# Reordering VectorE's weight sums and ScalarE's norms in a two-layer macaron transformer kernel with plain down projections

### Which function is being tuned?

```python
def ffn(x, w_gate, w_up, w_down):        # 3072 hidden, int32 weights / 127
    gate = einsum('bsd,hd->bsh', x, w_gate / 127)
    up   = einsum('bsd,hd->bsh', x, w_up / 127)
    return einsum('bsh,dh->bsd', silu(gate) * up, w_down / 127)

# layer 0: causal linear attention with 16 heads; layer 1: softmax attention, one head
x = x + 0.5 * ffn0(layernorm(x))
x = x + attn0(layernorm(x))
x = x + 0.5 * ffn0(layernorm(x))
x = x + 0.5 * ffn1(layernorm(x))
x = x + attn1(layernorm(x))
x = x + 0.5 * ffn1(layernorm(x))
```

### What does the change do?

No operation is added or taken away. On VectorE, the five sums of each weight set and the sums of x are given to other slots, and those beside the plain down projections move beside the quads; in the last group of f = 3 the sums of hidden blocks (`dve_h`) shift by one place. On ScalarE, where a plain down tile of the last group is followed by a quad, the norms of that tile and of the one before it (`late`) are no longer issued ahead of the quad: one stands between the seeds and the first Silu, the other between the first and the second Silu.

```diff
--- before.py
+++ after.py
@@ -906,15 +906,22 @@
             e.wait_ge(S[("a_ss", "v_hs")[n % 2]], k + 1)
         e.activation(SS[:, x:x + 512], pr[:, 0:512], AF.Copy, scale=scale).then_inc(S["a_c5"], 1)
 
-    def act_quad(e, w):
+    def act_quad(e, w, late):
+
         n, k = EI[w], QUAD[w[1:]]
         act_seed(e, w, 0, 1.0)
         act_seed(e, w, 1, 1.0)
+        if late:
+            act_rs(e, late - 1)
+            act_apply(e, late - 1)
         e.wait_ge(S["p_c"], n + 1)
         if k:
             e.wait_ge(S["v_hs"], k)
         e.activation(u(TMPS, 1024), lane_pair(w)[:, 0:1024], AF.Silu,
                      scale=INV127).then_inc(S["a_sc"], 1)
+        if late:
+            act_rs(e, late)
+            act_apply(e, late)
         e.wait_ge(S["v_gs"], k + 1)
         e.wait_ge(S["v_hc"], k + 1)
         e.activation(u(TMPS, 1024), SS[:, SXG:SXG + 1024], AF.Silu,
@@ -927,9 +934,11 @@
                 if i:
                     act_xev(e, i - 1, 6 + (i - 1) % 2)
             act_xev(e, 3, 7)
+        late = None
         for j, w in enumerate(RUNS[r]):
             if w[0] == "Q":
-                act_quad(e, w)
+                act_quad(e, w, late)
+                late = None
             elif w[0] == "S":
                 act_seed(e, w, 0, S_DOWN)
             elif w[0] == "U":
@@ -950,6 +959,9 @@
             elif w[0] == "P" and w[2] == 3:
                 f, g, i = w[1:]
                 n = 16 * NORMS[f] + i
+                if RUNS[r][j + 1:j + 2] and RUNS[r][j + 1][0] == "Q":
+                    late = n
+                    continue
                 if RUNS[r][j - 1] == ("P", f, g, i - 1) and (f or i <= 13):
                     act_rs(e, n - 1)
                     act_apply(e, n - 1)
@@ -1222,78 +1234,90 @@
     def dve_beside_quad(e, f, g, q, p, slot):
 
 
-        h = (f, g, q, p - 1) if p else half_before(f, g, q) + (2,)
-        h = seven(*h[:3]) and not (g == 0 and q == 0 and p == 0)
         hq = (f, g, q, p - 1) if p else half_before(f, g, q) + (2,)
-        if h and slot == 0:
-            dve_h(e, *hq, 0)
-        elif h and slot == 1:
-            dve_h(e, *hq, 1)
-            dve_h(e, *hq, 2)
-            dve_h(e, *hq, 3)
-        five = ((0,), (1, 2, 3), (), (4,))[slot]
-        if g == 0 and f != 2:
-            for j in five:
-                if p < 2:
-                    dve_w(e, f, 0, p + 1, j)
-                else:
-                    dve_w(e, f, 1, 0, j)
-            if f == 0 and p < 2 and slot == 3:
-                dve_x(e, 0, 0, 3 + p)
-            return
-        three = ((), (0,), (1,), (2,))[slot]
-        if q == 0 and p == 0:
-            if f == 2 and g == 0:
-                for j in five:
-                    dve_w(e, 2, 0, 1, j)
-            else:
-                for j in three:
-                    dve_w(e, f, g, 1, j)
+        if seven(*hq[:3]) and not (g == 0 and q == 0 and p == 0):
+            for j in ((0,), (1, 2, 3), (), ())[slot]:
+                dve_h(e, *hq, j)
+        if f == 2 and g == 0 and q == 0:
+            dve_beside_third(e, p, slot)
+        elif f == 1 and g == 3 and q == 1 and p:
+            dve_before_third(e, p, slot)
+        elif g == 0 and f != 2:
+            dve_beside_first(e, f, p, slot)
+        elif q == 0 and p == 0:
+            for k, j in (((), ((1, 2), (1, 3)), ((1, 4),), ((2, 0), (2, 1)))[slot]):
+                dve_w(e, f, g, k, j)
         elif q == 0 and p == 1:
-            if f == 2 and g == 0:
-                for j in five:
-                    dve_w(e, 2, 0, 2, j)
-                if slot == 3:
-                    dve_x(e, 2, 1, 0)
-            else:
-                for j in three:
-                    dve_w(e, f, g, 2, 2 + j)
+            for j in ((), (2, 3), (4,), ())[slot]:
+                dve_w(e, f, g, 2, j)
         elif q == 0:
             if seven(f, g, 0):
-                for j in three:
+                for j in ((), (0, 1), (2,), (3,))[slot]:
                     dve_wd(e, f, g, j)
-            elif f == 2 and g == 0:
-                for j in ((1,), (2, 3), (), (4,))[slot]:
-                    dve_x(e, 2, 1, j)
         elif p == 0:
-            if seven(f, g, 0):
-                for j in ((), (3,), (4,), ())[slot]:
-                    dve_wd(e, f, g, j)
+            if seven(f, g, 0) and slot == 1:
+                dve_wd(e, f, g, 4)
         elif p == 1:
             if g < 3:
-                for j in three:
-                    dve_w(e, f, g + 1, 0, 2 + j)
-            elif f == 1:
-                for j in five:
+                for j in ((), (0, 1), (2,), (3,))[slot]:
+                    dve_w(e, f, g + 1, 0, j)
+        elif g < 3:
+            for k, j in ((), ((0, 4),), (), ((1, 0), (1, 1)))[slot]:
+                dve_w(e, f, g + 1, k, j)
+        elif f == 3 and slot == 3:
+            dve_h(e, f, g, q, p, 0)
+
+    def dve_beside_first(e, f, p, slot):
+
+        if p == 0:
+            for k, j in (((1, 0),), ((1, 1), (1, 2), (1, 3)), ((1, 4),), ((2, 0),))[slot]:
+                dve_w(e, f, 0, k, j)
+        elif p == 1:
+            if slot < 2:
+                for j in ((1,), (2, 3, 4))[slot]:
+                    dve_w(e, f, 0, 2, j)
+            else:
+                dve_w(e, f, 1, 0, slot - 2)
+        else:
+            for k, j in (((0, 2),), ((0, 3), (0, 4)), (), ((1, 0), (1, 1)))[slot]:
+                dve_w(e, f, 1, k, j)
+            if f == 0 and slot in (1, 2):
+                dve_x(e, 0, 0, 2 + slot)
+
+    def dve_before_third(e, p, slot):
+        if p == 1:
+            if slot < 3:
+                for j in ((0,), (1, 2, 3), (4,))[slot]:
                     dve_w(e, 2, 0, 0, j)
-                if slot == 3:
-                    dve_x(e, 2, 0, 0)
-        elif f == 1 and g == 3:
-            for j in ((1,), (2, 3), (), (4,))[slot]:
+            else:
+                dve_x(e, 2, 0, 0)
+        elif slot < 3:
+            for j in ((1,), (2, 3), (4,))[slot]:
                 dve_x(e, 2, 0, j)
+        else:
+            dve_w(e, 2, 0, 1, 0)
+            dve_w(e, 2, 0, 1, 1)
+
+    def dve_beside_third(e, p, slot):
+        if p == 0:
+            for k, j in (((1, 2),), ((1, 3), (1, 4)), ((2, 0),), ((2, 1),))[slot]:
+                dve_w(e, 2, 0, k, j)
+        elif p == 1:
+            for j in ((2,), (3, 4), (), ())[slot]:
+                dve_w(e, 2, 0, 2, j)
+            if slot == 3:
+                dve_x(e, 2, 1, 0)
+        else:
+            for j in ((1,), (2, 3), (4,), ())[slot]:
+                dve_x(e, 2, 1, j)
 
     def dve_beside_half(e, f, g, q, r):
 
-        if q == 0 and g < 3 and r >= 2:
-            dve_w(e, f, g + 1, 0, r - 2)
-        elif q == 1 and g < 3:
-            if r < 2:
-                dve_w(e, f, g + 1, 1, 3 + r)
-            else:
-                dve_w(e, f, g + 1, 2, r - 2)
-        elif (f, g, q) == (3, 3, 0) and r >= 2:
-            dve_h(e, 3, 3, 1, 2, 2 * r - 4)
-            dve_h(e, 3, 3, 1, 2, 2 * r - 3)
+        if (f, g, q) == (3, 3, 0) and r == 2:
+            dve_h(e, 3, 3, 1, 2, 1)
+            dve_h(e, 3, 3, 1, 2, 2)
+        elif (f, g, q) == (3, 3, 0) and r == 3:
+            dve_h(e, 3, 3, 1, 2, 3)
 
     def dve_quad(e, w, left):
         f, g, q, p = w[1:]
@@ -1463,10 +1487,6 @@
                          RUNS[r][j + 1:j + 2] == (("P", f, g, i + 1),))
                 if g == 0 and f != 2 and i < 8:
                     dve_beside_down(e, f, i)
-                elif i < 8 and i >= 4:
-                    dve_beside_half(e, f, g, 0, i - 4)
-                elif 8 <= i < 12:
-                    dve_beside_half(e, f, g, 1, i - 8)
             elif w[0] == "U":
                 dve_mult(e, w)
                 dve_beside_unit(e, w[1], UNIT[w[1:]] - FIRST_U[w[1]] + 1)
```

### What does the profiler show before the change?

How to read it: one execution, slowest core, us unless ns; L and a number is a source line. 1 busy time by engine, 2 the same in 40 slices (tenths; PEclk the granted TensorE clock), 3 DMA queues, 4 the chain that set the end, 5 groups by cost and what they waited for, 6 DMA issues and landing times.

```text
span 2713.1 us, 36434 instructions; the slowest of 8 cores (2707.8 to 2713.1 us)
## 1 busy us (share of the span) xinstructions
PE 2540.5 (94%) x12356; PEld 1147.0 (42%) x12356; DVE 1558.4 (57%) x2131; ACT 749.3 (28%) x1282; POOL 93.5 (3%) x138
## 2 busy tenths in 40 slices
PE   6889999889999899998889999989999998899998
PEld 3334444344444344443334444434444443344443
DVE  6655565577776556456755555565244436545566
ACT  4212222454442221124412222242111221122222
POOL 0000000000000000000000000000000000000002
PEclk9999999999999999999989999999999999999999
DMA  8221223563345212222322132353011271312213
GB/s 196 47 39 33 38 47 56 104 98 62 64 71 78 47 25 47 39 47 56 60 42 43 28 55 37 57 85 56 9 32 32 47 135 22 54 32 39 47 24 124
DMA packets 208161, 152.96 MB, mean 56 GB/s; under 512 B 175472, under 2 KB 175600, under 8 KB 207984
## 3 DMA queue, kind: packets, MB, share of 16 engines
q0 software_dynamic: 30128, 90.19, 19.5%
q1 hardware_dynamic: 177856, 60.45, 10.9%
HBM read 189.41 MB, written 8.39 MB: 73 GB/s over the span
## 4 chain that ended last, share of the span: by engine, by line
PE 84%; DVE 7%; issue 4%; ACT 3%; DMA 1%; DVEq 0%; SPq 0%; ACTq 0%; POOLq 0%
PE P L406 40%; PE P L524 19%; PE P L818 4%; PE P L636 4%; PE P L806 4%; PE P L365 2%; PE P L374 2%; PE P L783 2%; PE P L537 2%; DVE SS L1316 1%; DVE U L1322 1%; PE P L470 1%; PE P L651 1%; PE P L762 1%; DVE R L1370 1%
## 5 line engine op out<-in xcount | busy, mean ns | idle before, releaser
L406 PE MATMUL P<-XT,U 128*128 128x512 bf16 x2784 | 689.9, 399 | 88.2 <-DVE U L1177 78.9
L524 PE MATMUL P<-U 128*128 128x512 bf16 x2880 | 627.6, 379 | 0.0
L406 PE MATMUL P<-U 128*128 128x512 bf16 x2088 | 501.5, 383 | 28.8 <-ACT P L899 25.1
L406 PEld LDWEIGHTS P<-XT,U 128*128 128x128 bf16 x2784 | 280.7, 101 | 452.8 <-issue 153.1
L524 PEld LDWEIGHTS P<-U 128*128 128x128 bf16 x2880 | 282.0, 98 | 339.6 <-issue 0.2
L1370 DVE SCALAR_TENSOR_TENSOR R<-P,R 128x1024 f32<-128x1024 f32 x240 | 292.2, 1218 | 175.0 <-PE P L524 174.9
L406 PEld LDWEIGHTS P<-U 128*128 128x128 bf16 x2088 | 202.7, 99 | 291.4 <-issue 75.5
L1336 DVE TENSOR_TENSOR SS<-P,SS 128x512 f32<-128x512 f32 x174 | 120.3, 691 | 328.3 <-PE P L406 328.2
L899 ACT ACTIVATE P<-P 128x512 f32<-128x512 f32 x182 | 105.9, 582 | 678.0 <-PE P L406 650.8
L1316 DVE TENSOR_TENSOR SS<-P,SS 128x1024 f32<-128x1024 f32 x174 | 212.8, 1223 | 70.4 <-PE P L406 70.3
L1309 DVE TENSOR_TENSOR U<-U,P 128x1024 bf16<-128x1024 bf16 x87 | 106.3, 1221 | 183.8 <-PE P L406 173.7
(11 more groups left out here) (106 smaller groups left out, 1702.3 us busy)
## 6 DMA issues: line engine op xcount, KB each, us to landing
U<-gu_h POOLq DMA_DIRECT2D x96, 512.0 KB, 7.2
U<-dn_h POOLq DMA_DIRECT2D x16, 1536.0 KB, 12.6
R<-x SPq DMA_DIRECT2D x16, 512.0 KB, 11.2
y<-R SPq DMA_DIRECT2D x16, 512.0 KB, 3.6
U<-wk_h POOLq DMA_DIRECT2D x2, 1024.0 KB, 9.7
U<-wq_h POOLq DMA_DIRECT2D x2, 1024.0 KB, 9.6
U<-wv_h POOLq DMA_DIRECT2D x1, 2048.0 KB, 22.1
U<-wo_h POOLq DMA_DIRECT2D x1, 2048.0 KB, 18.1
```

The costliest lines, as they stand in the source:

```text
L406: m = e.matmul(out, u(w0 + dc * 128, 128), mov(dc), start=start and dc == 0, stop=stop and dc == 3, skip_group_check=True)
L524: m = e.matmul(pr[:, half * 512:half * 512 + 512], u(hid(f, g, h, b) + (i % 4) * 128, 128), u(WD + h * 1024 + half * 512, 512), start=h == ...
```

### How long did it take before?

| | |
|---|---|
| time, median of 3 runs | 2717.46 us (2715.83 to 2718.09) |
| the profiled execution's own time | 2714.7 us |
| its span, slowest core | 2713.1 us (cores 2707.8 to 2713.1) |
| mean granted TensorE clock | 0.974 to 0.975 |
| PE busy | 2540.5 us (94%), 12356 matmuls |
| DVE busy | 1558.4 us (57%) |
| ACT busy | 749.3 us (28%) |
| chain that ended last | PE 84%, DVE 7%, issue 4%, ACT 3%, DMA 1% |

### What was expected?

TensorE was taken to set the pace, mostly standing still for VectorE. Weight-sum waits 116, x-sum waits 11 and norms 16 us sum to 143 us, little of it off the path: 2574 us, 5.3% faster, range 2556 to 2602 us.

### What happened to the run time?

Run time went down by 5.3%.

The changed kernel took 2567.38 us (median; the three later runs 2565.8 to 2567.7) against 2717.78 us before in the same comparison: 150.4 us less, ratio 0.9471, 95% interval 0.9398 to 0.9544. The forecast was 2574 us.

A forecast was written before the change was run, and what follows sets the result against it.

The forecast's parts named there:

- All 22 waits for a weight sum go: TensorE's 22 waits at quad starts (L1177) vanish once each set's last sum leaves slot 3: 78.9 us.
- The slow matmuls behind the waits: Quads behind the 22 weight-sum waits took 13.77 us at clock 0.88, not 12.10 at 1.00; 22 x 1.67 us more goes.
- The price of a wait as a fixed 1.67 us: At quads behind a wait: each wait costs 1.67 us more than its length, through the lower granted clock.
- Two waits for a sum of x: Two of TensorE's three L1138 waits go the same way: 8 + 2 x 1.67 = 11 us.
- The norms behind the seeds: At four seeds, two norms of 2.40 us each now stand behind: 4.8 of 6.3 us go, 4 us net, 16 in all.
- The delay of the Silus and the reloaded tables: On ScalarE at the four seeds: moved norms delay both Silus of that quad and reload tables, costing some 2 us.
- A few us back where a moved sum waits for its weights: On VectorE: a sum placed earlier may wait for its weights, so a few us may come back.
- The rival, waits that only move: Next link nearly as late; in 65 other quads a 0.69 us sum holds up TensorE's product: 2762 us; slower 0.03.

### Why was the prediction right, and where a term was off?

**Main cause.** The kernel before lost its time where the last weight sum that a quad (a run of 56 matmuls) needs stood behind the last product of the quad ahead of it on VectorE's in-order queue. TensorE stood still 22 times for 3.58 us (78.9 us), and ran at a lower clock behind nearly every one of these waits (174 of 176 over the eight cores). Moving only the last sum of each set, of weights and of x, to a place ahead of that product in the kernel before, with all else left, brought it from 2717.8 to 2580.2 us: 137.6 of the 150.4 us. The reverse holds too: twelve such weight sums put back behind that product in the changed kernel cost 66 us.

**All 22 waits for a weight sum go, 78.9 us.** Right. None of them is in the trace after, none moved elsewhere, and quads follow each other in 12.09 us.

**The slow matmuls behind the waits, 22 x 1.67 = 37 us.** Right in kind and nearly in size. In the trace before, on its slowest core, the first 12 matmuls behind each of the 22 waits take 4.2 to 5.3 us where 2.75 is the full-speed figure, some 38.5 us more in all. The windows show it as clock: 0.88 over the quad behind a wait, 1.00 over the next, the two levels being 1.2 and 2.4 GHz. That it was the waits' doing is shown by the changed kernel with twelve of them put back: quads of some 13.7 us at 0.88 came back behind ten of the twelve on the core that was read. The Trainium skill (page "TensorE: Matmul & The Clock Gate", Part 1) says that TensorE's clock is throttled by default and released by activity, and that the number of slow matmuls at a kernel's start varies from run to run with the phase of the gate. The traces agree with the first, by the clock of 0.88 behind a wait and 1.00 a quad later; that the phase decides here too would fit 4.44 us or 2.75 us behind waits of the same 2.25 us, but no run shows it.

**The price of a wait as a fixed 1.67 us.** This holds for the 22 waits of the kernel before and would mislead for shorter ones. Over the eight cores 27 of 96 waits of 2.25 us had slow matmuls behind them, 90 of 96 waits of 3.58 us put into the changed kernel, and 174 of 176 in the kernel before; behind the waits of 0.5 to 1.9 us for the seed after the change (core 3), none.

**Two waits for a sum of x, 11 us.** Right. Both of 4.2 us went; the quads behind them had taken 14.67 and 13.70 us instead of 12.09, so 8.4 + 4.2 = 12.6 us.

Together these terms give 78.9 + 38.5 + 12.6 = 130 us against the 137.6 us that the moved last sums brought by themselves. Three of the slow stretches ran on past their first 12 matmuls (quads of 14.7 to 14.9 us), which adds a little. The profiled executions of the two kernels differ by 133.4 us, so about half of the 8 us left over is how the medians differ from the executions whose traces are read here; the other half is not assigned.

**The norms behind the seeds (ScalarE's first eviction of a quad), 4 us in each of four places, 16 us.** The total was right, and in part by luck: with the norms put back the changed kernel lost 15 us, and the norms' change alone took 13 us off the kernel before, but this is a gain of some 24 us less a loss of some 8 us that the forecast did not have. The seed waits fell from 25.1 to 8.2 us, with the expected 4.8 us or nearly at each place, and the slow matmuls behind them went: a stretch of two quads fell from 34.0 us at a clock of 0.90 to 27.9 us at 1.00 (core 3, 475.48 to 509.50 before and 441.68 to 469.55 after), with 2.3 us less of busy TensorE. The delay of the Silus and the reloaded tables, put at some 2 us, cost less than 1 us: the wait for the first Silu rose from 0.87 to 1.32 us, and one of 0.48 us is new in the quad behind. So each place gave some 6 us and not 4. What the forecast left out is the norm's reader: the norm of tile 7 feeds a DMA transpose, and that one now started together with a weight load, took 9.4 us instead of 3.2 (core 3), and held VectorE in its queue at a sum of x, until TensorE waited 6.4 to 11.1 us, by core, for a product that had nothing to do with it. Holding that load back took away this wait on all cores and brought 8 us (2557.9 to 2560.7 us).

Reloading tables cost less than the Trainium skill gives for it. The Trainium skill (page "ScalarE: Activation LUTs", section "What ACT_TABLE_LOAD costs") gives about 1283 ns and another 1380 ns of drain for a switch. Here a load took 1.28 us the function behind it began 1.30 us after the load's start, and the load began as the instruction before it ended, so the measurement decides: no such drain shows (core 3 after, start us, us, engine, line, operation).

```profile
449.65 1.24 ACT L879 ACTIVATE U<-R,SM 128x1024 bf16<-128x1024 f32 x1
450.91 1.28 ACT L920 ACT_TABLE_LOAD   x1
452.20 1.02 ACT L920 ACTIVATE U<-P 128x1024 bf16<-128x1024 f32 x1
```

By the page's drain the two extra loads in each of the four places would have cost ScalarE up to 2 x 1.38 = 2.8 us more there, an estimate.

**A few us back where a moved sum waits for its weights.** Did not come about: TensorE waits for no weight sum at all.

**The rival, waits that only move, 2762 us.** Fell. Its condition was that the sums ahead of the product that closes a quad hold TensorE up in the other quads; these take 12.09 us with the sums in them, and VectorE is busy for only 7.5 us of such a quad. Even two sums between VectorE's first product and the additions behind it, in the kernel before with the last sums moved and nothing else, brought no wait.

### What carries over to other kernels?

When an engine stops again and again for the same short time, look at what stands ahead of the awaited operation in the in-order queue of the engine that it waits for, not at how busy that engine is: 22 additions of 0.69 us and two of 1.22 us, one place too late on an engine that was busy 57% of the time, cost 137 us. Count the clock with the wait: here it added half as much again at 3.6 us and fell off below. And before you delay an operation that is not urgent, follow its readers up to the next in-order queue: a norm that came some 7 us later, counted from the start of its quad, met a weight load and gave back a third of what the delay had brought.

### What did the runs show of the hardware?

- Behind equal waits TensorE's slow stretch comes or does not, more often behind longer ones: over eight cores behind 27 of 96 waits of 2.25 us, behind 90 of 96 waits of 3.58 us in one kernel and 174 of 176 in another.
- A slow stretch behind such a wait of 3.58 us mostly costs 1.67 us: a quad of 13.77 us at a granted clock of 0.88 instead of 12.10 us at 1.00.
- A DMA transpose of one 128 x 1024 tile took 3.2 us with no load beside it, and 9.4 to 14.1 us over the eight cores beside two loads of 512 KB.
